# Graph A's adjacency as one 1 MB transfer, and the warm-up products in two parts

### What does this kernel compute?

```python
x = x + relu(concat(LN(x), (adj / rowsum(adj)) @ LN(x)) @ weight + bias)      # graph layer
x = x + relu(expert_ffn(LN(x)))        # 32 experts of width 32, the best one for each node
x = x + attention(LN(x), adj, mask)    # sigmoid(s1 + s2) * adj, rows normalised
x = x + moe(LN(x) * gamma + beta)      # 8 experts of width 256, gelu, the best two, softmax weights
```

### What does the change do?

Graph A's adjacency is loaded by one transfer of 1 MB right behind its `x`, and graph B's `x` by one transfer of 256 KB behind that. The zero tile is 128x128, set by VectorE as its first step instead of GpSimd, and read by a broadcast of its first column. The warm-up has 7 products at the start and 6 more between `project_own(A)` and `gather0(A, 0)`. Both halves of B are now turned and projected before `gather0(A, 1)`, and `gather0(B, 0)` stands ahead of `route0(A, 0)`. ScalarE's `mask_weights` and VectorE's `narrow_identity` come later. The lists of all engines are interleaved anew down to the end, with the same steps in them.

```diff
-        warm = sb("warm", [P, BANK], BF16)
+        warm = sb("warm", [P, P], BF16)
...
         def _(eng):
             load_x(eng, A, 0)
             load_x(eng, A, 1)
-            load_adj(eng, A, 0)
-            load_x(eng, B, 0)
-            load_x(eng, B, 1)
-            load_adj(eng, A, 1)
+            load(eng, adj[A][:, :, :], adj_d[A], adj_in[A][0])
+            load(eng, xs[B][:, :, :], x_d[B], x_in[B][0])
...
-            eng.memset(warm[:, :], 0.0).then_inc(pool_set, 1)
...
-                    mm(up[i % 2][:, :], warm[:, 0:P], warm[:, :], start=True, stop=True)
+                    mm(up[i % 2][:, :], warm[:, :], warm[:, 0:1].to_broadcast([P, BANK]), start=True, stop=True)
...
-            eng.wait_ge(pool_set, 1)
-            keep_warm(13)
+            eng.wait_ge(warm_ok, 1)
+            keep_warm(7)
+            centre_near()
             turn(0, A, 0)
-            centre_near()
             turn(0, A, 1)
             centre_own()
             project0(A, 0)
             project0(A, 1)
             project_own(A)
+            keep_warm(6)
             gather0(A, 0)
             turn(0, B, 0)
+            turn(0, B, 1)
             project0(B, 0)
-            turn(0, B, 1)
+            project0(B, 1)
             gather0(A, 1)
-            project0(B, 1)
+            project_own(B)
             turn(1, A, 0)
-            project_own(B)
+            gather0(B, 0)
             route0(A, 0)
-            gather0(B, 0)
             gather0(B, 1)
             turn_first_choice()
+            up_products(0)
             turn(1, A, 1)
-            up_products(0)
+            up_products(1)
             take_out(0)
-            up_products(1)
+            score_weights()
             take_out(1)
...
-            mask_weights()
             centering()
             whole(0, A, 0)
...
             neighbours(A, 1)
+            mask_weights()
             whole(0, B, 0)
-            neighbours(B, 0)
             whole(0, B, 1)
             up0_rounded(0)
+            up0_rounded(1)
+            neighbours(B, 0)
+            neighbours(B, 1)
             whole(1, A, 0)
-            neighbours(B, 1)
             hi(1, A, 0)
-            up0_rounded(1)
             first_choice0()
...
+            v.memset(warm[:, :], 0.0).then_inc(warm_ok, 1)
             layer_stats(0, A, 0)
             layer_stats(0, A, 1)
             own(A)
-            narrow_identity()
             layer_stats(0, B, 0)
+            layer_stats(0, B, 1)
             aggregated(A, 0)
```

More of the change, by code:

```diff
@@ L184, in build @@
                              "w1up_in", "w1dn_in"))
-        x_in = [sems(f"x_in{h}") for h in range(HALVES)]
-        adj_in = [sems(f"adj_in{h}") for h in range(HALVES)]
+        x_in = [[sem(f"x_in{h}_a") for h in range(HALVES)], [sem("x_in_b")] * HALVES]
+        adj_in = [[sem("adj_in_a")] * HALVES, [sem(f"adj_in{h}_b") for h in range(HALVES)]]
         out_done = sems("out_done")
         pool_set, scores_ps, scores_ok = (sem(n) for n in ("pool_set", "scores_ps", "scores_ok"))
+        warm_ok = sem("warm_ok")
         numbers_ok, masks_ok, ident_b_ok, first_choice, first_choice_ps, first_choice_ok = (
@@ L213, in build @@
         BIASES_DONE = 12
-        POOL_SET = 7
+        POOL_SET = 6
         def part_of(n):
@@ L247, in load_x @@
             at = slice(h * HT, (h + 1) * HT)
-            load(eng, xs[g][:, at], x_d[g, :, at], x_in[h][g])
+            load(eng, xs[g][:, at], x_d[g, :, at], x_in[g][h])
         def load_adj(eng, g, h):
             at = slice(h * HN, (h + 1) * HN)
-            load(eng, adj[g][:, :, at], adj_d[g][:, :, at], adj_in[h][g])
+            load(eng, adj[g][:, :, at], adj_d[g][:, :, at], adj_in[g][h])
         @block.sync
@@ L324, in _ @@
             inv_std(0, B, 0)
+            inv_std(0, B, 1)
             inv_std(1, A, 0)
-            inv_std(0, B, 1)
             inv_std(1, A, 1)
@@ L330, in _ @@
             inv_std(1, B, 0)
+            inv_std(2, A, 0)
             inv_std(1, B, 1)
-            inv_std(2, A, 0)
             inv_std(2, A, 1)
@@ L364, in turn @@
                 if l == 0:
-                    eng.wait_ge(x_in[h][g], 16)
+                    eng.wait_ge(x_in[g][h], 16)
                 else:
@@ L404, in gather0 @@
                 need(f"ysb_ok{g}", ysb_ok[g], HALVES)
-                eng.wait_ge(adj_in[h][g], 16)
+                eng.wait_ge(adj_in[g][h], 16)
                 for t in range(h * HT, (h + 1) * HT):
@@ L463, in up_products @@
                 elif n >= FAR_FIRST - 2:
-                    mm(up[n % 2][:, HALF[1]], warm[:, 0:P], warm[:, 0:HN], start=False, stop=True, skip_group_check=True)
+                    mm(up[n % 2][:, HALF[1]], warm[:, :], warm[:, 0:1].to_broadcast([P, HN]), start=False, stop=True,
+                       skip_group_check=True)
             def take_out(n):
@@ L610, in _ @@
             up_products(5)
-            score_weights()
             turn_choice0(A, 1)
             take_out(5)
+            down0(1)
             up_products(6)
             take_out(6)
-            down0(1)
             up_products(7)
+            take_out(7)
             down0(2)
-            take_out(7)
             down0(3)
+            down0(4)
             up_products(8)
-            down0(4)
+            up_products(9)
             down0(5)
-            up_products(9)
             down0(6)
+            turn(1, B, 0)
             up_products(10)
             down0(7)
-            turn(1, B, 0)
             up_products(11)
@@ L631, in _ @@
             up_products(12)
+            down0(9)
             route0(B, 0)
-            down0(9)
             up_products(13)
             down0(10)
+            up_products(14)
             down0(11)
+            turn_choice0(B, 0)
             down0(12)
-            up_products(14)
             up_products(15)
-            turn_choice0(B, 0)
             down0(13)
             down0(14)
+            up_products(16)
             down0(15)
             turn(1, B, 1)
-            up_products(16)
             up_products(17)
+            down0(16)
             route0(B, 1)
             turn(2, A, 0)
-            down0(16)
             up_products(18)
@@ L652, in _ @@
             up_products(19)
+            project1(A, 0)
             turn(2, A, 1)
-            project1(A, 0)
+            up_products(20)
+            down0(18)
             project1(A, 1)
-            up_products(20)
             turn_choice0(B, 1)
+            up_products(21)
             first_score(A)
-            down0(18)
             down0(19)
-            up_products(21)
             down0(20)
+            down0(21)
             up_products(22)
+            up_products(23)
             gather1(A, 0)
@@ L678, in _ @@
             up_products(28)
+            down0(26)
             turn(3, A, 0)
-            down0(26)
             up_products(29)
             down0(27)
+            up_products(30)
             down0(28)
-            up_products(30)
+            down0(29)
             turn(3, A, 1)
-            down0(29)
+            down0(30)
             up_products(31)
@@ L690, in _ @@
             up_products(32)
-            down0(30)
             down0(31)
+            project1(B, 0)
             up_products(33)
-            project1(B, 0)
             up_products(34)
-            up_products(35)
             down1(32)
             turn(2, B, 1)
+            up_products(35)
             up_products(36)
-            up_products(37)
             project1(B, 1)
             down1(33)
+            turn_weights1(A)
             first_score(B)
+            up_products(37)
+            up_products(38)
             down1(34)
+            up_products(39)
             down1(35)
             down1(36)
-            down1(37)
-            up_products(38)
             gather1(B, 0)
             gather1(B, 1)
-            up_products(39)
             gather1(B, 2)
@@ L714, in _ @@
             up_products(40)
+            up_products(41)
+            down1(37)
+            up_products(42)
+            up_products(43)
             down1(38)
-            up_products(41)
-            up_products(42)
             down1(39)
-            up_products(43)
+            turn(3, B, 0)
+            turn(3, B, 1)
             up_products(44)
-            down1(40)
-            turn(3, B, 0)
             up_products(45)
-            down1(41)
-            turn_weights1(A)
-            turn(3, B, 1)
+            route1(B)
+            bias_products(A)
             up_products(46)
             up_products(47)
-            route1(B)
-            bias_products(A)
-            down1(42)
+            down1(40)
             up_products(48)
             up_products(49)
+            down1(41)
+            down1(42)
+            up_products(50)
             down1(43)
-            up_products(50)
+            turn_weights1(B)
             up_products(51)
+            up_products(52)
             down1(44)
-            up_products(52)
             up_products(53)
             down1(45)
```

(108 more changed lines are left out.)

11 lines of the change are left out of this document (2 added, 9 removed).

### What does the profiler show before the change?

The page is one execution under the profiler, slowest core; times in us unless marked ns, Lnnn a source line. Parts: engine busy times, 40 slices in busy tenths (PEclk is TensorE's granted clock), DMA queues, the critical chain, the costliest instruction groups (busy, mean ns, idle before and its releaser), DMA issues.

```text
span 121.1 us, 2493 instructions; the slowest of 8 cores (120.5 to 121.1 us)
## 1 busy us (share of the span) xinstructions
PE 114.8 (95%) x887; PEld 105.9 (87%) x887; DVE 79.5 (66%) x345; ACT 73.7 (61%) x149; POOL 19.9 (16%) x41
## 2 busy tenths in 40 slices
PE   5996899999999999999999999999999999999990
PEld 2486789999999999999989999889988999999990
DVE  0416899999986748798894592886497004858172
ACT  4470461669999999999786685357746552223500
POOL 5220242583220200024220000040020000000000
PEclk9999999999999999999999999999999999999999
DMA  3699999820000000000000000000000000002002
GB/s 118 139 247 286 334 307 313 311 122 0 5 3 0 0 0 5 0 3 0 5 0 0 0 0 5 0 0 0 0 3 3 5 0 0 0 0 88 4 0 87
DMA packets 4428, 7.25 MB, mean 60 GB/s; under 512 B 448, under 2 KB 3776, under 8 KB 4160
## 3 DMA queue, kind: packets, MB, share of 16 engines
q1 hardware_dynamic: 4128, 6.83, 18.6%
q10 hardware_dynamic: 288, 0.26, 0.6%
HBM read 6.56 MB, written 0.52 MB: 59 GB/s over the span
## 4 chain that ended last, share of the span: by engine, by line
PE 84%; DMA 7%; DVE 5%; SPq 1%; issue 1%; DVEq 0%
PE wide_a L504 12%; PE wide_b L504 10%; PE up L350 10%; PE up L352 9%; PE up L351 9%; DMA adj_a<-in_adj 7%; PE wide_a L488 6%; PE wide_b L488 6%; PE wide_b L408 3%; PE wide_a L548 3%; PE wide_b L548 3%; DVE xs_b L1238 2%; PE wide_a L408 2%; PE wide_a L531 1%; PE up L472 1%; PE tr_a L370 1%
## 5 line engine op out<-in xcount | busy, mean ns | idle before, releaser
L853 ACT ACTIVATE hid<-up,later 128x256 f32<-128x256 f32 (+1 forms) x64 | 36.7, 579 | 22.5 <-PE up L352 20.6
L1238 DVE SCALAR_TENSOR_TENSOR xs_b<-wide_b,wsel_b,xs_b 128x128 f32<-128x128 f32 x30 | 8.5, 345 | 13.7 <-PE wide_b L504 13.7
L504 PEld LDWEIGHTS wide_a<-raw_dn,hid 128*128 128x128 f32 x128 | 16.1, 191 | 0.9
L504 PE MATMUL wide_a<-raw_dn,hid 128*128 128x128 f32 x128 | 16.4, 275 | 0.0
L504 PEld LDWEIGHTS wide_b<-raw_dn,hid 128*128 128x128 f32 x120 | 14.2, 192 | 0.4
L504 PE MATMUL wide_b<-raw_dn,hid 128*128 128x128 f32 x120 | 14.4, 275 | 0.0
L296 POOL TENSOR_TENSOR rstd_a<-var_a,half 128x2 f32<-128x2 f32 x8 | 5.7, 715 | 28.2 <-DVE var_a L1041 28.2
L296 POOL TENSOR_TENSOR rstd_b<-var_b,half 128x2 f32<-128x2 f32 x8 | 5.8, 721 | 27.7 <-DVE var_b L1041 27.7
L488 PE MATMUL wide_b<-raw_0dn,hid 128*128 128x128 f32 x64 | 9.3, 276 | 0.0
L488 PE MATMUL wide_a<-raw_0dn,hid 128*128 128x128 f32 x64 | 9.2, 278 | 0.0
L1238 DVE SCALAR_TENSOR_TENSOR xs_a<-wide_a,wsel_a,xs_a 128x128 f32<-128x128 f32 x32 | 9.0, 344 | 0.1
(11 more groups left out here) (255 smaller groups left out, 255.6 us busy)
## 6 DMA issues: line engine op xcount, KB each, us to landing
adj_a<-in_adj SPq DMA_DIRECT2D x2, 512.0 KB, 8.9
adj_b<-in_adj SPq DMA_DIRECT2D x2, 512.0 KB, 10.9
raw_up<-in_w1up SPq DMA_DIRECT2D x1, 1024.0 KB, 13.6
raw_dn<-in_w1dn SPq DMA_DIRECT2D x1, 1024.0 KB, 15.3
raw_0up<-in_w0up SPq DMA_DIRECT2D x1, 512.0 KB, 10.3
raw_0dn<-in_w0dn SPq DMA_DIRECT2D x1, 512.0 KB, 11.6
later<-in_later SPq DMA_DIRECT2D x1, 471.0 KB, 11.3
first<-in_first ACTq DMA_DIRECT2D x2, 128.0 KB, 3.6
```

What stands on the lines that cost most here:

```text
L504: return mm(summed_in(g, u // PER_E1, t), hid[:, n % HELD, at], raw_dn[:, u * D:(u + 1) * D], start=start, stop=stop, skip_group_check=True)
L853: act(hid[:, n % HELD, at], up[n % 2][:, at], func, bias=col(bias, u, u + 1), scale=sign).then_inc(hid_ok, 1)
L1238: last = v.scalar_tensor_tensor(xs[g][:, t], summed_in(g, e, t), wsel[g][:, t, e:e + 1], xs[g][:, t], ALU.mult, ALU.add)
```

### How long did it take before?

| what | before |
|---|---|
| time, median of 3 runs | 123.17 us (122.97 to 123.51) |
| time of the profiled execution | 122.9 us |
| its span, slowest core | 121.1 us |
| spans of the 8 cores | 120.5 to 121.1 us |
| TensorE matmul busy | 114.8 us (95%) |
| VectorE busy | 79.5 us (66%) |
| ScalarE busy | 73.7 us (61%) |
| moved by DMA | 7.25 MB |
| granted TensorE clock, mean of the cores | 0.998 to 1.0 |

### What happened to the run time?

The edit cost 1.3% of the run time.

| | before | after |
|---|---|---|
| time, median of 4 runs each | 123.30 us (122.97 to 123.51) | 125.03 us (124.39 to 125.73) |
| ratio, 95% interval | | 1.0129 (1.0066 to 1.0191) |
| median core of the profiled run | 120.9 us | 122.3 us |
| its slowest core | 121.1 us | 123.9 us |

The change makes the kernel 1.7 us slower. The four times after are not one cluster. They are 124.39, 124.59, 125.48 and 125.73, and in the last two one core of the eight shows a mean granted TensorE clock of 0.985 or 0.986 and ends at 123.7 or 123.9 us, 0.7 or 1.1 us behind the next slowest. The other two are still 1.1 and 1.3 us above the median before, so about 0.5 us of the 1.7 goes with these single cores and 1.2 us is there without them.

What follows compares the result with a forecast made beforehand. TensorE was taken to set the time, through the first gather's start plus remaining idle time. A 0.9 us later gather less 0.4 for B's wait gave half a microsecond; less 0.2 for long rows, 123.5 us, range 122.4 to 124.4.

Steps and rivals of the forecast that it cites:

- The seven at the start cost nothing; the six fall into the wait.: Front of the kernel on TensorE: seven warm-up products cost nothing, and six further ones fit into the wait before the first gather.
- The first gather starts 0.9 us later.: Graph A's first gather on TensorE: waiting for all of the adjacency, landing at about 11.2 us, delays its start by 0.9 us.
- The forecast of 11.2 for the landing: Graph A's whole adjacency: about 12.7 us today, 11.8 without graph B's x ahead, about 11.2 with long rows.
- a term of 0.5 us for long rows: Graph A's adjacency load: 8 KB rows instead of 1 KB move half a megabyte at 334 instead of 247 GB/s, saving 0.5 us.
- the further 0.2 us taken off for long rows in the first six microseconds: Loads at the start: long rows may also save time in the first six microseconds, for which 0.2 us was taken off.
- The gather starts at 10.26 us, after 1.42 us of waiting.: Kernel before, TensorE: the first half of graph A's adjacency releases the first gather at 10.26 us, after 1.42 us of waiting.
- Turning both halves of B takes most of the 0.47 us back.: Before graph B's first projection: turning both halves first recovers most of TensorE's 0.47 us wait for ScalarE's copy, counted as 0.4.
- The later reordering acts where TensorE is already full.: Lists after the front: their new order acts where TensorE has no idle time, so no time was counted for it.

### Why was the prediction wrong?

The forecast was 123.5 us with a range of 122.4 to 124.4, within half a per cent of before; measured were 125.03, ratio 1.0129 (1.0066 to 1.0191).

**Main cause.** The first gather of graph A starts 1 us later on the mean of the eight cores (10.96 against 9.97 us), and nothing later gives it back: the mean span grows by 1.6 us (122.5 against 120.9). The gather is later because it waits for 1 MB, which landed at 10.6 us on the mean, and because seven warm-up products instead of thirteen leave TensorE slow on some cores. On three of eight cores the first eight projections take 1.9 to 2.1 us instead of 1.16, and the gather starts 0.5 to 0.9 us after its data has landed. In two of four runs one core also has a mean clock of 0.985 or 0.986. In the one that was profiled its clock is at 1.2 GHz when the gather begins, after 2.6 us without work, and it needs 3.47 us for 16 products that take 1.95 to 2.02 at 2.4 GHz. The two runs without such a core took 124.4 and 124.6 us, so this accounts for about 0.5 of the 1.7 us in the median. Of the growth of the mean span the later start explains 1.0 and the slow gather of that one core 0.2; the remaining 0.4 to 0.5 us lie behind the gather and belong to the new order of the lists.

The runs that part these: with 13 warm-up products at the start and 6 ahead of the gather, and the rest as changed, the kernel took 124.12 us, with no half pace in its profile and no fallen clock in four runs. With the old lists put back under the new loads and the 7 and 6 products it took 124.43 us (ratio 1.0145) and showed both, the second in one run of four. With the new loads alone it took 123.83 us (ratio 1.0077), with no half pace; three of its ten runs had cores at 0.986. Half pace was seen in none of the six profiles with 13 products at the start and in three of the four with 7 (on 3, 3, 1 and 0 cores of eight), so it goes with the short start, though not every time. The fallen clock does not need the short start: it came in three of four runs with 13 products at the start and none later. It goes with the new loads: it came in none of four runs with the old loads and the rest changed, and in two of 37 of the kernel before. The two profiles that hold it show it after the idle wait for the 1 MB, of 1.9 and 2.6 us. The run with the old loads put back in the changed kernel took 124.43 us and gives no size for the loads, as the new order of ScalarE then waits for weights that come later (up to 1.5 us on TensorE).

**"The seven at the start cost nothing; the six fall into the wait."** This step failed, and by the medians it is the largest miss: six more products at the start took back 0.9 us, or 0.4 by the ratios. The products were costed by the time that they take, not by the pace of what follows them. TensorE finished the seven at 4.2 us and then went through short pieces with gaps of up to 0.8 us. On cores 2, 4 and 6 its products stayed at half pace until 9 to 10.5 us. There the six did not fall into a wait: they stood in front of a gather whose data was there or landed before they ended. On the other cores they ended at 8.8 to 9.6 us, before the landings at 10.1 to 11.3, so they did not bridge the wait either.

**"The first gather starts 0.9 us later."** The size was right, 0.99 on the mean, but in part by luck. The adjacency landed at 10.6 us on the mean, which is 0.8 later than the old start with the 0.15 us from landing to first product; the half pace made up the rest. The forecast of 11.2 for the landing was late for the core it was made for, which had it at 10.8. It also held a term of 0.5 us for long rows moving at 334 instead of 247 GB/s. In the two slices from 6 to 12 us that core moved 263 and 263 GB/s after, against 247 and 286 before, so this gain is not in the rows, and neither is the further 0.2 us taken off for long rows in the first six microseconds. Why the landing came earlier than forecast even so is open.

**"The gather starts at 10.26 us, after 1.42 us of waiting."** That was one core. The others had waited 0 to 0.55 us for the adjacency and started at 9.64 to 10.26. The first halves landed at 8.8 to 10.2 us, but TensorE was busy until 9.6 or so, which hid most of that spread. After, the landings of the whole lie 1.2 us apart and set the start directly on the five cores that wait for them.

**"Turning both halves of B takes most of the 0.47 us back."** The wait ahead of B's first projection fell to 0.26, but on the mean nothing was given back. From the first gather to the first expert product the kernel before needed 11.6 us; after, 11.55 on the seven cores with an undisturbed gather, with 0.2 us of A's second turn still to come. What took it is a wait that the forecast did not have. VectorE now does the statistics of both halves of B, whose `x` lands at 11.1 to 11.9 us, ahead of A's result, and a power on GpSimd that A needs takes 1.20 instead of 0.70 us beside VectorE's split of the weights. On four cores TensorE waits 0.24 to 0.87 us for A's normalised tile. On cores 4 and 6, which do not wait, the same stretch is 11.17 us. So a core whose gather starts as early as before still ends late: one with a start at 10.23 us has a span of 122.2, where a start at 10.26 had 121.1 before. With both statistics moved behind A's result the kernel took 126.12 us, as they then stand in the middle of A's chain on all cores. No run puts VectorE's old order back alone, so its share in the time stays open. With 13 products at the start and the new loads in both, the new lists make the mean span 0.5 us longer (121.9 against 121.4) at the same start of the gather.

**"The later reordering acts where TensorE is already full."** TensorE was full there with the old lists. The new ones make a wait of 0.33 us for ScalarE near 63 us, on all eight cores, where `down0(30)` no longer stands between two expert steps while ScalarE loads a table (1.28 us). With the old lists put back that wait was gone. The same idea hid a second effect: with the new loads alone, GpSimd's bias steps begin 1.05 us earlier on the mean and slow VectorE beside them. Holding them back took the kernel from 123.83 to 123.52 us (ratios 1.0077 and 1.0038, whose intervals overlap). In the whole change the direct cost of these bias steps to TensorE is small, 0.15 to 0.23 us on four cores, since another step stands ahead of the turn there.

What is not settled: how the 1.7 us divide between transfer, warm-up and lists in hundredths, since the intervals of the single parts overlap and the landing itself moved by 0.6 us between two runs of the same loads; and that the shorter idle stretch is what kept the clock up with 13 products at the start and 6 later, which four runs make likely and no more.

### What carries over to other kernels?

Warm-up products are worth the pace of the work behind them: before they are cut or moved, read on every core how fast the next products run, and whether the filler ends when the awaited data lands. Here it ended 2.6 us before on one core and 0.5 to 0.9 us after on three, and both cost time. Where all cores start with loads, the slowest landing of eight sets the time, so a change to the first transfers is judged by the gather's start on all cores and not on the core of the page. An earlier transfer also starts whatever waits for it, so ask which engine that is and what it will run beside. And when a list is reordered for one engine, follow the steps that another engine must now do first: here VectorE's statistics of graph B, which wait for the later load, stood ahead of graph A's result.

### What did the runs show of the hardware?

- Products can run at half pace while the granted-clock column says 1.00: core 4 after, 4.9 to 8.6 us, where a 128x128 float32 product takes 421 ns against 275 at full pace, and eight span 2.07 us against 1.16. The column did show a later fall on another core (0.50). Early in a trace the durations have to be read instead.
- GpSimd and VectorE slow each other. A pair of VectorE's TENSOR_SCALAR on 128x128 float32 took 0.60 us without GpSimd's bias steps and 0.93 beside them. The other way round, GpSimd's power on 128x2 took 0.70 us beside VectorE's statistics and 1.20 beside VectorE's TENSOR_TENSOR that splits the weights. By the Trainium skill, "GPSIMD Engine Reference", section Specifications, GpSimd's interfaces to SBUF are shared with VectorE, with contention when VectorE's instruction runs in a 2-port performance mode or has two SBUF inputs. The second pair of numbers agrees with that; the first slows an instruction of VectorE with one tensor input, and no row here shows in which mode it ran.
- The same 1 MB, issued at 1.65 us, landed at 10.1 to 11.3 us in one run and at 9.7 to 10.6 in another, and within one run 0.9 to 1.2 us apart between cores.
